# Layer 1's attentions: another order of projection, values products, spread and output, and the mask first or last by its neighbours

### Which function is being tuned?

```python
h = layer_norm(x, gamma)
q, k, v = split(h @ W_fused)            # q: 16 heads of 64, k and v: one head of 64
sim = einsum('bhid,bjd->bhij', q * SCALE, k)
sim = where(causal, neg, sim)
attn = softmax(sim, axis=-1)
out = einsum('bhij,bjd->bhid', attn, v)
y = x + out @ W_attn_out + swiglu(ff) @ W_ff_out
...
q = layer_norm(y, ca_gamma) @ W_q;  k, v = split(layer_norm(context, ctx_gamma) @ W_kv)
sim = einsum('bhid,bjd->bhij', q, k)    # no mask
out = einsum('bhij,bjd->bhid', softmax(sim), v)
return y + out @ W_out
```

### What was edited?

The values products of a window are issued in one piece, in the step in which the first half stood. The projection of two later chunks comes one step earlier, right behind them and one unit's scores; the output products come one step earlier, right behind the spread. DVE normalises one step earlier, ahead of that step's maxima, and adds the output ahead of a step's maxima and not at its end. The output has other columns of PSUM bank 5, apart from the values products'. In the causal attention the mask's product is the first or the last of a unit's accumulation, by `mask_last`. The computed result is the same.

```diff
--- before.py
+++ after.py
@@ -1290,8 +1290,8 @@
         def chunks_at(n):
             if n in (0, 1, 3):
                 return {0: (2, 3), 1: (4, 5), 3: (6, 7)}[n]
-            c = 8 + (n - 9) // 4 * 2
-            return (c, c + 1) if n >= 9 and n % 4 == 1 and c < 4 * B else ()
+            c = 8 + (n - 8) // 4 * 2
+            return (c, c + 1) if n >= 8 and n % 4 == 0 and c < 4 * B else ()
 
         def staged_by(w):
             return min(8 + 2 * w, 4 * B)
@@ -1307,21 +1307,33 @@
                 mm = nc.tensor.matmul(ps[:, chunk_bank(n), S * s:S * s + S], w1[:, at:at + P], hT[:, S * b:S * b + S], start=True, stop=True)
             mm.then_inc(A.projected.sem, 1)
 
+        def mask_last(u):
+
+            return u % 4 in (0, 2) or u % 4 == 1 and bool(chunks_at(u - 1))
+
         def wide_score(pe, A, u):
             b, qt, nk = u // UNITS, u // 4 % 2, A.keys(u)
             until(pe, A.staged, 4 * b + u % 4 + 1)
             if u >= 2:
                 until(pe, A.exped, u - 1)
             banks = [ps[:, 2 * (u % 2) + p, :].rearrange("p (s k) -> p s k", s=2) for p in range(2)]
-            if A.causal:
+
+            def mask(first):
                 for p in range(2):
-                    nc.tensor.matmul(banks[p][:, :, nk - P:nk], identb[:, :], causalb[:, :].unsqueeze(1).broadcast_to([P, 2, P]),
-                                     start=True, stop=False, skip_group_check=True)
+                    mm = nc.tensor.matmul(banks[p][:, :, nk - P:nk], identb[:, :], causalb[:, :].unsqueeze(1).broadcast_to([P, 2, P]),
+                                          start=first, stop=not first, skip_group_check=True)
+                return mm
+
+            if A.causal and not mask_last(u):
+                mask(True)
+            opens = not A.causal or mask_last(u)
             for s in range(2):
                 for p in range(2):
                     r = slice(DH * p, DH * p + DH)
                     last = nc.tensor.matmul(banks[p][:, s, 0:nk], q_chunk(b, u % 4)[r, s, tile(qt)], k_wide[r, S * b:S * b + nk],
-                                            start=not A.causal, stop=True, skip_group_check=A.causal)
+                                            start=opens and (s == 0 or not A.causal), stop=not (A.causal and opens), skip_group_check=A.causal)
+            if A.causal and mask_last(u):
+                last = mask(False)
             last.then_inc(A.scored.sem, 1)
 
         def wide_widen(pe, A, w):
@@ -1334,33 +1346,34 @@
                 last = nc.tensor.transpose(ps[:, 6 + c // 4, tile(c % 4)], inverse_spread[:, tile(c)], ident[:, :])
             last.then_inc(A.widened.sem, 1)
 
-        def wide_weigh(pe, A, w, part):
+        def wide_weigh(pe, A, w):
             blocks = A.keys(4 * w) // BLOCK
-            if part == 0:
-                until(pe, A.turned, 4 * w + 4)
-                until(pe, A.widened_sb, w + 1)
-                until(pe, A.staged, staged_by(w))
-                if w:
-                    A.added(pe, w)
-                else:
-                    pe.wait_ge(A.v_sems[3], 16 * 4 * BLOCKS)
+            until(pe, A.turned, 4 * w + 4)
+            until(pe, A.widened_sb, w + 1)
+            until(pe, A.staged, staged_by(w))
+            if w:
+                A.added(pe, w)
+            else:
+                pe.wait_ge(A.v_sems[3], 16 * 4 * BLOCKS)
             turned = A.turned_out(w).rearrange("p (c h k) -> p c h k", c=8, h=2)
-            for j in range(blocks // 2 * part, blocks // 2 * part + blocks // 2):
+            for j in range(blocks):
                 for i in range(BLOCKS):
                     for p in range(2):
                         r = slice(BLOCK * i, BLOCK * i + BLOCK)
                         last = nc.tensor.matmul(ps[DH * p:DH * p + DH, 4 + i, 0:S], v_rep[r, 8 * (w // 2) + j, :],
                                                 turned[r, :, p, BLOCK * j:BLOCK * j + BLOCK], start=(j == 0), stop=(j == blocks - 1),
                                                 skip_group_check=True)
-            if part:
-                last.then_inc(A.weighed.sem, 1)
+            last.then_inc(A.weighed.sem, 1)
+
+
+        OUT1 = slice(S, S + P)
 
         def wide_out(pe, A, w):
             until(pe, A.normed, 2 * w + 2)
             until(pe, A.staged, min(9 + 2 * w, 4 * B))
             for c in range(8):
                 at = A.base + 9 * P + DH + P * c
-                last = nc.tensor.matmul(ps[:, 5, 0:P], w1[:, at:at + P], outs[:, w // 2 % 2, c, tile(w % 2)], start=(c == 0), stop=(c == 7))
+                last = nc.tensor.matmul(ps[:, 5, OUT1], w1[:, at:at + P], outs[:, w // 2 % 2, c, tile(w % 2)], start=(c == 0), stop=(c == 7))
             last.then_inc(A.outed.sem, 1)
 
         def wide_pe(pe, A):
@@ -1374,14 +1387,12 @@
                     wide_score(pe, A, n + 1)
                 for c in chunks_at(n):
                     wide_project(pe, A, c)
+                if n % 4 == 3 and n >= 7:
+                    wide_weigh(pe, A, (n - 7) // 4)
                 if n % 4 == 1 and 5 <= n < WIDE_UNITS + 5:
                     wide_widen(pe, A, (n - 5) // 4)
-                if n % 4 == 2 and n >= 10:
-                    wide_out(pe, A, (n - 10) // 4)
-                if n % 4 == 3 and n >= 7:
-                    wide_weigh(pe, A, (n - 7) // 4, 0)
-                if n % 4 == 0 and n >= 8:
-                    wide_weigh(pe, A, (n - 8) // 4, 1)
+                if n % 4 == 1 and n >= 9:
+                    wide_out(pe, A, (n - 9) // 4)
 
         def wide_act(act, A):
             def stage(n):
@@ -1447,8 +1458,12 @@
 
             maxima(0)
             for n in range(WIDE_UNITS + 7):
-                if n % 4 == 1 and n >= 9:
-                    normalise((n - 9) // 4)
+                if n % 4 == 0 and n >= 8:
+                    normalise((n - 8) // 4)
+                if n % 4 == 2 and n >= 10:
+                    w = (n - 10) // 4
+                    until(v, A.outed, w + 1)
+                    add(w)
                 if n + 1 < WIDE_UNITS:
                     maxima(n + 1)
                 if n % 4 == 0 and 4 <= n < WIDE_UNITS + 4:
@@ -1457,10 +1472,6 @@
                     nc.vector.reciprocal(rsum[:, w % 4, :], sums[:, w % 4, :]).then_inc(A.inverted.sem, 1)
                 if 1 <= n <= WIDE_UNITS:
                     turn(n - 1)
-                if n % 4 == 2 and n >= 10:
-                    w = (n - 10) // 4
-                    until(v, A.outed, w + 1)
-                    add(w)
 
         def wide_pool(pool, A):
             for w in range(WINDOWS):
@@ -1585,12 +1596,12 @@
             wide_keys_dve(v, v1[0])
 
             def add_a(w):
-                nc.vector.tensor_tensor(h1T[:, tile(w)], h1T[:, tile(w)], ps[:, 5, 0:P], ALU.add).then_inc(y1, 1)
+                nc.vector.tensor_tensor(h1T[:, tile(w)], h1T[:, tile(w)], ps[:, 5, OUT1], ALU.add).then_inc(y1, 1)
 
             wide_dve(v, A1a, add_a)
             wide_values_dve(v, v1[1], VALUES_BANK[1])
             norm_dve(v, 5, h1T, hT, col(C_CA), bank=4, after_copies=lambda v: wide_keys_dve(v, v1[1]))
-            wide_dve(v, A1b, lambda w: residual(v, (P * w, P * w + P), ps[:, 5, 0:P], 2))
+            wide_dve(v, A1b, lambda w: residual(v, (P * w, P * w + P), ps[:, 5, OUT1], 2))
 
         f1 = {x: sem(f"F1_{x}") for x in ("turned", "tokens", "spread", "spread_sb", "hot", "sent", "gathered",
                                           "up", "gelu", "down", "out", "pick", "y")}
```

### Where does the old version spend its time?

How to read it: one execution, slowest core, us unless ns; L and a number is a source line. 1 busy time by engine, 2 the same in 40 slices (tenths; PEclk the granted TensorE clock), 3 DMA queues, 4 the chain that set the end, 5 groups by cost and what they waited for, 6 DMA issues and landing times.

```text
span 718.9 us, 16493 instructions; the slowest of 8 cores (708.9 to 718.9 us)
## 1 busy us (share of the span) xinstructions
PE 626.6 (87%) x6940; PEld 421.9 (59%) x6940; DVE 399.1 (56%) x771; ACT 320.1 (45%) x966; POOL 78.3 (11%) x109
## 2 busy tenths in 40 slices
PE   5479998999999879998979999778987979997748
PEld 3236666333364657676756777666965336776537
DVE  2687743543542476677368888744145554443734
ACT  2236563211322577675278677512223424342441
POOL 1602110000000110101000010110006003320200
PEclk9769896898979999999999999987987999998978
DMA  7799405100010300000210000051021022004000
GB/s 195 176 195 269 157 2 189 46 1 0 28 72 0 60 1 2 2 2 2 41 19 3 2 2 2 2 199 38 1 103 41 1 53 85 4 5 176 1 0 5
DMA packets 34937, 39.22 MB, mean 55 GB/s; under 512 B 14256, under 2 KB 32560, under 8 KB 33968
## 3 DMA queue, kind: packets, MB, share of 16 engines
q1 hardware_dynamic: 34864, 38.17, 19.0%
HBM read 31.28 MB, written 4.78 MB: 50 GB/s over the span
## 4 chain that ended last, share of the span: by engine, by line
PE 75%; DVE 13%; ACT 5%; issue 3%; DMA 3%; SPq 0%; POOL 0%; DVEq 0%; ACTq 0%
PE ps L1323 6%; PE ps L1352 5%; PE ps L1123 5%; PE ps L1135 5%; PE ps L1124 4%; PE ps L1307 4%; PE ps L1363 4%; PE ps L308 3%; PE ps L776 2%; PE ps L332 2%; PE ps L2022 2%; PE ps L1651 2%; PE ps L1334 2%; DVE arena L1443 2%; PE ps L1630 2%
## 5 line engine op out<-in xcount | busy, mean ns | idle before, releaser
L1425 DVE TENSOR_REDUCE negmax<-ps 128x4 f32<-128x1024 f32 (+1 forms) x64 | 69.5, 1087 | 46.2 <-PE ps L1323 45.8
L1399 ACT ACTIVATE prob<-ps,negmax 128x256 f32<-128x256 f32 (+1 forms) x176 | 76.9, 460 | 23.9 <-DVE negmax L1425 23.8
L1162 DVE TENSOR_TENSOR prob<-prob,ps 128x512 f32<-128x512 f32 (+1 forms) x36 | 22.6, 628 | 60.9 <-ACT prob L1152 60.9
L1152 ACT ACTIVATE prob<-ps 128x512 f32<-128x512 f32 (+1 forms) x36 | 19.8, 550 | 81.5 <-PE ps L1087 56.7
L833 DVE TENSOR_REDUCE km<-ps 128x2 f32<-128x512 f32 x64 | 41.2, 686 | 13.0 <-PE ps L736 11.8
L1123 PE MATMUL ps<-hT,mA 128*128 128x512 f32 (+1 forms) x88 | 40.6, 549 | 0.6 <-DVE km L1062 0.5
L1135 PE MATMUL ps<-prob,mA 128*128 128x512 f32 (+1 forms) x88 | 38.8, 540 | 2.4 <-DVE prob L1167 1.8
L1399 ACT ACTIVATE km<-ps,negmax 128x256 f32<-128x256 f32 (+1 forms) x80 | 35.0, 463 | 10.2 <-DVE negmax L1425 10.1
L1124 PE MATMUL ps<-hT,mA 128*128 128x512 f32 (+1 forms) x88 | 39.1, 530 | 0.0
L1470 POOL COPY probT<-rsum 128x1024 f32<-128x1024 f32 x16 | 16.7, 1041 | 204.4 <-DVE rsum L1457 204.4
L1399 ACT ACTIVATION_READ_ACCUMULATOR prob<-ps,negmax 128x1 f32 x176 | 38.2, 217 | 0.0
(11 more groups left out here) (368 smaller groups left out, 1298.4 us busy)
## 6 DMA issues: line engine op xcount, KB each, us to landing
arena<-in_e SPq DMA_DIRECT2D x2, 4096.0 KB, 14.2
arena<-qkscratch SPq DMA_DIRECT2D x16, 256.0 KB, 5.3
qkscratch<-arena SPq DMA_DIRECT2D x16, 192.0 KB, 4.9
mA<-in_m SPq DMA_DIRECT2D x1, 3072.0 KB, 11.0
w<-in_w SPq DMA_DIRECT2D x1, 2240.0 KB, 18.2
mA<-v_all SPq DMA_DIRECT2D x32, 64.0 KB, 2.1
w<-in_relv SPq DMA_DIRECT2D x1, 2048.0 KB, 7.4
mA<-in_m SPq DMA_DIRECT2D x1, 1920.0 KB, 11.6
```

The source lines that it names most:

```text
L1162: nc.vector.tensor_tensor(a, g_sb[:, n % 2, 0:wide_], ps[:, M.gate_bank(n), 0:wide_], ALU.mult).then_inc(M.mixed, 1)
L1399: last = nc.scalar.activation(A.probs(u)[:, nk * i:nk * i + nk], ps[:, 2 * (u % 2) + p, :].rearrange("p (s k) -> p s k", s=2)[:, s, 0:nk], ...
L1425: nc.vector.tensor_reduce(negmax[:, u % 2, :], s, X, ALU.max, negate=True).then_inc(A.maxed.sem, 1)
```

### How long did it take before?

| | before |
|---|---|
| time, median of 3 runs | 720.4 us |
| profiled execution: its own time, and its span on core 7 | 720.68 us, 718.9 us |
| spans of the 8 cores | 708.9 to 718.9 us |
| PE busy | 626.6 us (87%) |
| DVE busy | 399.1 us (56%) |
| ACT busy | 320.1 us (45%) |
| chain that ended last, PE's share | 75% |
| scores, chain share of L1323 | 6% |
| values products, L1352 | 5% |
| projection, L1307 | 4% |
| output, L1363 | 4% |
| spread, L1334 | 2% |
| normalise, L1443 | 2% |

### What was predicted before the run?

The prediction took PE to bound the kernel where the change acts; 5 us from fewer tile-shape changes and 2.2 us at the attention ends gave 7.2 us off 720.4, or 713.2 us, range 709.0 to 717.5 us.

### Faster or slower?

Change in run time: +0.69%.

The changed kernel takes 723.77 us (median of 20 runs, 720.25 to 729.32), the kernel before 718.91 us (median of 20 runs). The ratio is 1.0069, with a 95% interval of 1.0045 to 1.0094: slower by 0.7%, about 5 us.

The account below looks back on a forecast made before the run.

Parts of the forecast that it names:

- Where the change acts, and what bounds it: Middle of the cross attention: PE bounds, busy 19.81 of 20 us, so only less PE time or a shorter wait helps.
- Fewer changes of tile shape, 5 us: Both attentions' windows: 40 fewer changes at 0.19 us each make 7.6 us, of which two thirds, 5 us, were counted.
- The end of each attention, 2.2 us saved: Last spread of each attention: its wait after the last inverse falls from 2.6 to 1.5 us, 1.1 us saved twice.
- The late windows, counted as neither gain nor loss: Windows without a projection: PE has slack, DVE and ACT set the pace, so two thirds of 7.6 us were counted.
- The strongest way to end slower, 722.6 us: Normalise delays maxima, exponentials and scores; half its 1.18 us lost in 16 windows costs 9.4 us; slower had chance 0.07.

### Why was the prediction wrong?

**Where the change acts, and what bounds it: right.** The prediction had PE bound the middle of both attentions. It is busy 20.00 of 20 us in the middle of the cross attention of the changed kernel, and the time moved with PE's order and waits.

**Fewer changes of tile shape, 5 us: borne out in sum, and if anything small.** The prediction counted 0.19 us for each change of tile shape that the new order takes away. With the changed order, but the inverse of the softmax sums taken ahead of normalise, the causal loop took 107.4 us against 111.6 with no clock lost on either side, and the cross loop 119.0 us on a core without lost clock and 120.7 with 1.7 us lost, against 122.5. One middle window of the cross attention takes 12.43 us instead of 13.12, 0.69 us where two changes of shape at 0.19 us were counted; the short wait of the projection for normalise is gone too, so the price of a change of shape is not shown apart from the waits. Putting the mask back to first place alone made the causal loop 1.8 us longer (115.7 against 113.9, means over the cores).

**The end of each attention, 2.2 us saved: this step failed, and with it the forecast.** In the kernel before, PE's last spread (which puts the inverse of the softmax sums on the right partitions, after a copy by GpSimd) came 2.6 us after that inverse, behind a turn and normalise. With normalise ahead of the inverse the prediction expected 1.5 us, and from inverse to spread it is 1.3 us now. But it counted from the inverse on, as if the inverse came no later than before. DVE works through its queue in order, and the change puts normalise, which waits for the whole values product, and a maxima ahead of the inverse. So at the end normalise (1.17 us), inverse (0.17) and GpSimd's copy (1.05) came one behind another, where the copy had been hidden behind turn and normalise. From the start of the last maxima to the last spread of the causal attention it was 6.3 us before and 6.0 us in the changed kernel, 0.3 us saved where 1.1 was forecast; with the inverse taken ahead of normalise it was 4.9 us. PE idled for 4.1 us ahead of that spread instead of 1.6, and at the end of the cross attention for 2.7 us instead of 1.5. Over both loops PE's spread waited 12.8 us for GpSimd on core 3; in the kernel before it waited 6.3 us for normalise.

**The late windows, counted as neither gain nor loss: wrong in the same way.** In windows without a projection nothing covers the 1.05 us of the copy. One takes 12.3 us in the changed kernel (inverse to inverse, core 3, 431.76 to 444.06 us) and 12.0 before (core 7, 439.06 to 451.07). The last three of the cross attention, from spread to spread on core 0, take 34.2 us before and 35.1 us in the changed kernel; with the inverse ahead of normalise they take 33.2 us.

**The clock was left out of the sum.** In or just behind the longer gap the clock fell to 0.50, the 1.2 GHz level, on all eight cores at the end of the causal loop; on core 3 the output there took 3.43 us instead of 1.79. On one die it lay at 0.81 in the middle and late cross loop besides. In all, the two loops lost 5.1 us of clock on cores 0, 2 and 3 and 10.9 us on the slowest core, against 0.0 on six cores before and 1.8 us on its slowest. With the lost clock taken off, the loops would take some 231 us on most cores, against 234.1 before and 226.4 with the inverse ahead of normalise (107.4 and 119.0 us, both measured with no clock lost). So, as an estimate, the inverse's place costs nearly 5 us in waits, and the clock turned the 3 us that were left of the gain into a loss.

**The strongest way to end slower, 722.6 us, came near the measured 723.77 us by luck: the mechanism was another.** It had normalise delay the maxima and the exponentials. With normalise still ahead of the maxima and only the inverse moved to the front, the kernel was not slower than before (0.9969, interval 0.9936 to 1.0003). The delay that cost the time was the inverse's.

**The main cause of the measured outcome is the place of one DVE instruction per window, the inverse of the sums.** Behind normalise and maxima it puts GpSimd's copy on PE's path, and at the end of the causal attention the clock fell in or just behind the longer gap that this leaves in PE's work. Two runs show it from both sides: with the inverse moved to the front in the changed kernel, the ratio to the kernel before goes from 1.0069 to 0.9969; with the inverse moved behind normalise in the kernel before, and nothing else changed, the ratio is 1.0183 (1.0151 to 1.0215). Each ratio is to the kernel before timed beside it. Even with the inverse in front the change saves 0.3%, by the interval at most 0.6%, and not the 1% forecast: the slowest of eight cores gained some 2.5 us where the average core gained 4.8.

**What stays open.** The share of the 0.81 clock in the 5 us is not settled. It showed on cores 4 to 7 in the one profile of the changed kernel, in no later profile at that place, and a kernel with pauses of PE was slower without showing that they bring clock back. Nor is it shown why a gap of 2.0 or 2.7 us at the end brought the clock down on some cores and not on others.

### What carries over to other kernels?

When an operation moves forward in an in-order engine's queue, list what now stands behind it, and who waits for each of those: here a 0.17 us inverse starts a chain over two other engines. Time such a step from the last event that the change does not move, and not from the operation that it moves. A producer with a remote, slow consumer belongs ahead of one that itself waits. A helper engine at 11% is no reason to leave it out of the sum: what counts is whether its 1 us is covered at the moment when the busy engine wants it. And on eight cores a gain in the average core's time is worth less at the slowest, if the clock then differs more between them.

### What did the runs show of the hardware?

- A gap of PE in a loop that is otherwise busy can cost more than itself. Core 3 of the changed kernel was busy 1.14 of 4 us, then ran at a granted clock of 0.50 through the next spread and output, which took 1.97 and 3.43 us instead of 1.09 and 1.79.
- The longer gap brought the clock down more often. At the end of the causal loop, on cores whose clock stood at 1.00 until then, PE idled just ahead of the last spread for 1.6 us in the kernel before, and the clock fell to 0.50 on none of 8 cores. It idled for 2.0 us in the kernels with the inverse ahead of normalise, and the clock fell on 13 of 18 cores; for 2.7 us in the kernel before with the inverse behind normalise, on 4 of 8; for 4.1 us in the changed kernel and those with pauses or with the mask first, on 22 of 22. The gaps are not alike in what stands around them, so this is a count and not a rule.
- A bf16 mask product of two matmuls takes 0.22 us behind products of its own tile shape (output) and 0.32 to 0.33 us behind scores; where it stands moved the causal loop by 1.8 us in all.
- Four cores of one die went to a clock of 0.81 together in the middle of the cross attention, without a gap of PE, while the other die's four stayed at 1.00 with the same program. In later profiles it was pairs: with the inverse ahead of normalise cores 2 to 5 lay at 0.81 through the whole causal loop, and cores 0 and 1 of one die and 6 and 7 of the other at 1.00, but for short stretches at 0.50 on cores 0 and 1.
